# Graph attention, two layers: VectorE moves layer 0's sums out of PSUM and adds a scaled-down mean and weight in the same instruction

### What is the reference?

```python
h = jnp.maximum(_layernorm(x, axis=-1), 0.0)
h = jnp.einsum('bnf,of->bno', h, W)
e = leaky_relu(s_src[:, :, None] + s_dst[:, None, :])
e = jnp.where(adj == 0, NEG_INF, e)
alpha = softmax(e, axis=-1)
x = x + jnp.einsum('bij,bjo->bio', alpha, h)      # layer 0
...
x = x + layer1(x)                                 # four heads of 64 columns
```

### What was edited?

ScalarE's copy of accA to numA (event EA) is taken off ScalarE. VectorE does the move instead, with an addition of a row `little_mean` that holds 2^-100 times the mean in its 256 columns and 2^-100 in its weight column, spread over the four blocks. The event EA moves from behind the four A events of the last head to behind the first two groups of that head in the common order. A row without a neighbour then has the sum 2^-100 times the mean and the weight 2^-100, so that the division gives the mean; in other rows the addition is lost in rounding. X1 loses the four additions of the flagged mean (L1039), one of the two flags and the maximum with TINY.

```diff
             else:
-                events += [a[0], a[1], a[2], a[3]] + ea + [g[0], g[1]] + load
+                events += [a[0], a[1], a[2], a[3]] + [g[0], g[1]] + ea + load
                 events += [g[2], g[3]] + x1 + eb
...
-        work = [e for e in events if e[0] in ("A", "G", "X1", "X2", "X3")]
+        work = [e for e in events if e[0] in ("A", "EA", "G", "X1", "X2", "X3")]
...
+            pool.memset(little_mean[:, F:F + 1], LITTLE)
...
-                    elif e[0] == "EA":
-
-                        act.wait_ge(S["tile_free"], NJ * n + (RING + NJ))
-                        act.wait_ge(S["x1_ready"], n + 1)
-                        nc.scalar.activation(numA[:, :, :], accA[:, :, 0:F + 1], ACT.Copy)\
-                            .then_inc(S["a_moved"], 1)
...
-                        nc.vector.tensor_scalar(mean_h[0][:, :], misc_ps[:, 0:E0], 1.0 / N, None, ALU.mult)\
+                        nc.vector.tensor_scalar(little_mean[:, 0:F], misc_ps[:, 0:F], LITTLE / N, None, ALU.mult)\
...
+                    if e[0] == "EA":
+                        dve.wait_ge(S["tile_free"], NJ * n + (RING + NJ))
+                        dve.wait_ge(S["x1_ready"], n + 1)
+                        nc.vector.tensor_tensor(numA[:, :, :], accA[:, :, 0:F + 1],
+                                                little_mean[:, :].unsqueeze(1).to_broadcast([P, CH, F + 1]),
+                                                ALU.add).then_inc(S["a_moved"], 1)
+                        continue
...
                         dve.wait_ge(S["a_moved"], n1 + 2)
-                        nc.vector.tensor_scalar(alone_now[:, :], numA[:, :, F], 0.0, None, ALU.is_equal)
-                        nc.vector.tensor_scalar(alone[:, c1, :], numA[:, :, F], 0.0, None, ALU.is_equal)
-                        nc.vector.tensor_scalar(denA[:, :], numA[:, :, F], TINY, None, ALU.max)\
-                            .then_inc(S["a_den"], 1)
-                        dve.wait_ge(S["a_den"], n1 + 1)
-                        nc.vector.reciprocal(denA[:, :], denA[:, :]).then_inc(S["a_rec"], 1)
-                        xs = xb[:, n1 % XSLOTS, :, :]
-                        for k in range(CH):
-                            last = nc.vector.scalar_tensor_tensor(
-                                out=xs[:, k, :], in0=mean_h[0][:, 0:F], scalar=alone_now[:, k:k + 1],
-                                in1=xs[:, k, :], op0=ALU.mult, op1=ALU.add)
-                        last.then_inc(S["a_sum"], 1)
+                        nc.vector.tensor_scalar(alone[:, c1, :], numA[:, :, F], LITTLE, None, ALU.is_equal)
+                        nc.vector.reciprocal(denA[:, :], numA[:, :, F]).then_inc(S["a_rec"], 1)
                         continue
...
-                        dve.wait_ge(S["a_sum"], n1 + 1)
```

More of the change, by code:

```diff
@@ L43, in gat_two_layers @@
     TINY = 1.2e-38
+    LITTLE = 2.0 ** -100
     CHUNKS = B * NC
@@ L94, in vector_order @@
                     out_order += [e]
-            elif e[0] in ("X1", "X2", "X3"):
+            elif e[0] in ("EA", "X1", "X2", "X3"):
                 out_order += [e]
@@ L159, in gat_two_layers @@
         ident = sb("ident", [P, P])
-        mean_h = [sb("mean_h0", [P, E0]), sb("mean_h1", [P, E1])]
+        little_mean = sb("little_mean", [P, F + 1])
+        mean_h = sb("mean_h", [P, E1])
         ysum = sb("ysum", [P, 2, KC, NC])
@@ L169, in gat_two_layers @@
         minus_one = sb("minus_one", [P, CH])
-        alone_now = sb("alone_now", [P, CH])
         rstd = sb("rstd", [P, 2, NC, CH])
@@ L212, in gat_two_layers @@
             misc_done misc_used tile_ready tile_free c_ready c0_ready n_ready bits_ready bits_free
-            a_moved a_den a_rec a_sum x1_ready mean_added b_moved b_sum b_rec b_den x2_ready
+            a_moved a_rec x1_ready mean_added b_moved b_sum b_rec b_den x2_ready
             out_done rows_out rb_in0 rb_in1 rb_in2 rb_in3 rb_in4 rb_spread rb_made passed""".split()
@@ L913, in mean @@
                     if L == 0:
-                        nc.vector.tensor_scalar(mean_h[0][:, :], misc_ps[:, 0:E0], 1.0 / N, None, ALU.mult)\
+                        nc.vector.tensor_scalar(little_mean[:, 0:F], misc_ps[:, 0:F], LITTLE / N, None, ALU.mult)\
                             .then_inc(S["misc_used"], 1)
                     else:
-                        nc.vector.scalar_tensor_tensor(out=mean_h[1][:, :], in0=misc_ps[:, 0:E1], scalar=1.0 / N,
+                        nc.vector.scalar_tensor_tensor(out=mean_h[:, :], in0=misc_ps[:, 0:E1], scalar=1.0 / N,
                                                        in1=bias[:, :], op0=ALU.mult, op1=ALU.add)\
@@ L1020, in steps @@
                             last = nc.vector.scalar_tensor_tensor(
-                                out=xk, in0=mean_h[1][:, :].rearrange("p (h e) -> p h e", h=H)[:, :, 0:C],
+                                out=xk, in0=mean_h[:, :].rearrange("p (h e) -> p h e", h=H)[:, :, 0:C],
                                 scalar=alone[:, c, k:k + 1], in1=xk, op0=ALU.mult, op1=ALU.add)
```

### Where does the old version spend its time?

The page is one execution under the profiler, slowest core; times in us unless marked ns, Lnnn a source line. Parts: engine busy times, 40 slices in busy tenths (PEclk is TensorE's granted clock), DMA queues, the critical chain, the costliest instruction groups (busy, mean ns, idle before and its releaser), DMA issues. The chain is left out here.

```text
span 2472.0 us, 55957 instructions
## 1 busy us (share of the span) xinstructions
PE 2242.0 (91%) x22198; PEld 1997.5 (81%) x22198; DVE 1941.4 (79%) x3342; ACT 1570.3 (64%) x3162; POOL 971.0 (39%) x1293
## 2 busy tenths in 40 slices
PE   4998999989999899999999899998999989995776
PEld 3776988868887788878898698886888778884765
DVE  1558788788886888877888778878888688886997
ACT  4106666776665866667667666677666586664674
POOL 2111344514544154432544244451454415441466
PEclk9998999999999999999999899999999999998899
DMA  7761254324443144431443224442444314300110
GB/s 130 91 76 23 35 83 78 59 44 75 75 67 50 36 74 76 64 61 31 74 74 55 58 36 82 83 59 39 76 74 66 52 36 66 57 19 26 32 36 23
DMA packets 196580, 145.12 MB, mean 59 GB/s; under 512 B 142944, under 2 KB 144096, under 8 KB 196320
## 3 DMA queue, kind: packets, MB, share of 16 engines
q1 hardware_dynamic: 177888, 107.98, 18.3%
q0 software_dynamic: 18432, 33.56, 16.1%
HBM read 191.50 MB, written 50.66 MB: 98 GB/s over the span
## 5 line engine op out<-in xcount | busy, mean ns | idle before, releaser
L613 ACT ACTIVATE shared<-Rb,w 128x512 int8<-128x512 f32 x1728 | 1080.0, 721 | 333.2 <-DVE shared L1084 327.7
L802 PE MATMUL accA<-S,shared 128*128 128x257 f32 x4096 | 968.9, 389 | 37.0 <-DVE shared L1012 33.4
L802 PEld LDWEIGHTS accA<-S,shared 128*128 128x128 f32 x4096 | 768.0, 193 | 140.6 <-DVE shared L1012 40.9
L820 PE MATMUL accB<-Sw,shared 128*128 128x130 f16 x7680 | 749.0, 220 | 49.5 <-DVE shared L1088 45.4
L826 PE MATMUL accB<-Sv,shared 128*128 128x130 f16 x7680 | 749.4, 220 | 0.0
L1012 DVE SCALAR_TENSOR_TENSOR shared<-Rb,w,mask 128x512 f32<-128x512 f32 x512 | 446.1, 885 | 253.3 <-PE accA L802 239.2
L820 PEld LDWEIGHTS accB<-Sw,shared 128*128 128x128 fp8e4 x7680 | 521.1, 98 | 106.6 <-issue 75.0
L446 POOL TENSOR_TENSOR shared<-shared 128x520 f32<-128x520 f32 x128 | 165.3, 1291 | 953.3 <-ACT shared L658 940.4
L826 PEld LDWEIGHTS accB<-Sv,shared 128*128 128x128 fp8e4 x7680 | 514.6, 98 | 0.0
L1088 DVE TENSOR_TENSOR shared<-shared,mask 128x512 uint32<-128x512 uint32 x512 | 416.7, 814 | 10.4
L1084 DVE TENSOR_TENSOR shared<-shared,mask 128x512 uint32<-128x512 uint32 x432 | 324.6, 751 | 60.6 <-ACT shared L613 54.3
(11 more groups left out here) (97 smaller groups left out, 1669.0 us busy)
## 6 DMA issues: line engine op xcount, KB each, us to landing
Rb<-R_dram SPq DMA_DIRECT2D x152, 256.0 KB, 3.3
adj_bytes<-in_adj POOLq DMA_DIRECT2D x128, 256.0 KB, 5.3
xb<-in_x SPq DMA_DIRECT2D x32, 512.0 KB, 3.9
out<-xb SPq DMA_DIRECT2D x32, 512.0 KB, 2.8
mask<-adj_bytes SPq DMA_TRANSPOSE x128, 4.4
shared<-in_W SPq DMA_DIRECT2D x2, 256.0 KB, 3.0
R_dram<-R_rows SPq DMA_DIRECT2D x8, 32.0 KB, 1.8
a_cols<-in_a SPq DMA_DIRECT2D x8, 0.2 KB, 10.7
```

Of the source, the lines that this page charges most:

```text
L613: last = nc.scalar.activation(cmp[:, slot, jj // 2, of_pair(jj % 2, 0, CI)], Rb[:, h, :], ACT.Sign, bias=w[1][:, JG * g + jj, h:h + 1], sc ...
L802: last = nc.tensor.matmul(accA[:, k, 0:F + 1], tiles[:, j % RING, k * P:(k + 1) * P], S0[:, j, 0:F + 1], start=j == 0, stop=j == NJ - 1)
L820: nc.tensor.matmul(acc[:, bank, col:col + NP], bits[:, g % BRING, 1, jj // 2, of_pair(jj % 2, k * P, P)], Sw[:, j, h, :, :].rearrange("p a ...
```

### How long did it take before?

| What | Value |
|---|---|
| median of 3 runs | 2476.73 us (2473.46 to 2477.2) |
| the profiled execution | 2473.74 us, span 2472.0 us |
| TensorE (PE) busy | 2242.0 us, 91% |
| VectorE (DVE) busy | 1941.4 us, 79% |
| ScalarE (ACT) busy | 1570.3 us, 64% |
| GpSimd (POOL) busy | 971.0 us, 39% |
| mean granted TensorE clock | 0.972 |

### What happened to the run time?

The edit cost 1.4% of the run time.

The changed kernel takes 2510.55 us (median of 4 runs, 2509.31 to 2512.74) against 2476.97 us for the kernel before in the same runs (2473.46 to 2478.83). The ratio is 1.0135, with a 95% interval of 1.0122 to 1.0147: slower by 1.35%, or 33.6 us. The profiled execution took 2512.74 us with a span of 2510.9 us; its distance to the span before is 38.9 us, 5 us more than the medians differ.

The account below looks back on a forecast made before the run. TensorE sets the pace, held up by VectorE after chunk changes inside AB phases. 21 x 2.3 = 48 us, less 2 us for lighter contention, gave +46 us: 2523 us, range 2496 to 2541, slower with chance 0.85.

Parts of the forecast that it names:

- the delay per chunk change: At 21 chunk changes inside AB phases, TensorE was to start head 0's group 2 2.3 us later.
- the term of 48 us: Loss over the chunk changes inside AB phases: 21 x 2.3 = 48 us, which TensorE can't win back.
- By work alone VectorE gains about 1.5 us per chunk: On VectorE, 2.4 us of additions and about 0.3 us of small operations go; a move near 1.24 us comes.
- VectorE itself stands there for some 4.9 us: Before accA's move VectorE waits some 4.9 us, in which it formerly did work ahead for the next chunk.
- TensorE starts that group 2.3 us later: Head 0's group 2 after a chunk change: its mask ends at 2191.6 against 2189.27, delaying TensorE 2.3 us.
- The allowance of 2 us in all for lighter contention: In the stretch moved by the change, contention may be lighter; 2 us were taken off the whole loss.
- the old 1.08 us: TensorE's wait, before the change, for the last S mask of head 0's group 2 after a chunk change.
- At phase ends X1 to X3 start behind the move and two groups of masks, a us or so later per phase at most: At phase ends, X1 to X3 were to start at most a us or so later per phase.
- Phase A gets a little shorter: In phase A the change was to save a little time; no size was given.
- The strongest way to the other side: VectorE's slack absorbs the stall, shorter X1 removes 21 waits of 1.08 us: about 2455 us; over 0.2% faster had chance 0.09.

### Why was the prediction right in its direction and range, and where it was off?

The main cause of the measured 33.6 us is the place of VectorE's wait, not its work. In the changed kernel VectorE, whose instructions run in a fixed order, stands 4.86 us before the move of accA in every AB chunk, while two groups of layer 1's masks that TensorE needs next are unmade. With that wait alone, nothing moved, and the four additions of the flagged mean left out (rows without a neighbour then don't get the mean), the kernel took 2498.64 us where it took 2429.42 us without the wait: 69.2 us. With the same move behind all four groups, and the additions dropped as in the change, the kernel took 2449.1 us, 1.2% faster than before, and the wait was 0.95 us.

The account in medians: leaving out the four additions gives back 48.6 us; the wait takes 69.2 us; the move itself and what else tells the changed kernel from the one with the wait alone take 2510.55 - 2498.64 = 11.9 us. The sum is +32.5 us by construction, since each kernel is compared with the next; the 1 us to the measured +33.6 us lies between the two measurements of the kernel before, 2476.97 us and 2478.0 us. The terms are not free of TensorE's clock: over the run it was granted at 0.975 to 0.978 without the additions, at 0.970 to 0.971 with the wait and at 0.968 to 0.970 in the kernel before beside them. In the 21 chunk changes inside AB phases (from the end of one chunk's accA to the end of the next), where the profiled executions of these three had the full clock, the additions are worth 34.3 us and the wait 60.5 us.

The step of the forecast whose size was off is the delay per chunk change, put at 2.3 us: it was 1.64 us, so the term of 48 us measured 21 x 1.64 = 34.4 us. The time still fell into the range. What else changed between the two profiled executions nearly cancels: 5 us of half clock in the chunk changes, 3.7 us ahead of the first move and 1.2 us in phase A on one side, 5.4 us less across the phase changes on the other.

Point by point:

- "By work alone VectorE gains about 1.5 us per chunk": right in kind. VectorE's busy time fell by 52.4 us over 32 chunks, 1.6 us each. The move was put at 1.24 us from an instruction of like size in SBUF and took 1.228 us. The Trainium skill, VectorE: DVE Perf Modes, in its section on the TRN2 errata, gives 120 cycles plus one per element from PSUM at 0.96 GHz, an estimate of 1148 / 0.96 = 1196 ns; the trace is 3% above it.
- "VectorE itself stands there for some 4.9 us": 4.86 us in each of the 28 AB chunks.
- "TensorE starts that group 2.3 us later", and 21 x 2.3 = 48 us: a size that was off. The S mask of head 0's group 2 ended 17.1 us after accA was complete before, and 18.9 us after it in the changed kernel: 1.8 us later and not 2.3. The estimate took 20.9 us of VectorE's work minus what was dropped, with each instruction as long as before. The four additions of X2, which put the result into x, took 2.48 us there and 1.66 us in the changed kernel, and the first small operation of X1, just ahead of them, 1.09 us against 0.65 us. In exchange VectorE's second set of compares (C0) took 2.58 us, not 2.10 us. The allowance of 2 us in all for lighter contention was of the right sign and too small. Besides, the chunk change it read had a wait of 1.08 us, the shortest of the 21, whose mean is 1.23 us. The chunk changes grew by 1.64 us each where TensorE's clock stayed full, and by 1.89 us over all 21; half clock behind 7 of the stalls, about 5 us in all, had no term in the sum.
- Where TensorE would wait: forecast at group 2, in the place of the old 1.08 us. It first waits at group 1 (1.86 or 2.3 us), and at group 2 for 0.8 us or less.
- "At phase ends X1 to X3 start behind the move and two groups of masks, a us or so later per phase at most": the bound holds. The seven stretches across a phase change lost 5.4 us in all, but by the clock: TensorE was at half clock there for 92 us before and for 72 us after. Those with a granted clock of 0.94 took 116.5 to 116.7 us before and 116.9 to 117.1 us after (the first phase change apart); one with 0.96 took 115.4 us in both kernels. In the last six of them TensorE's first wait is 2.16 us long and comes 10.26 us after accA is complete in both kernels; it is for ScalarE's normalisation of the finished graph's first chunk, whose statistics (X3) stand three chunks earlier in the order, so X1 to X3 of the last chunk did not set it.
- "Phase A gets a little shorter": it did not. Its three chunk changes took 93.12 us in place of 91.92 us; the first had TensorE at half clock for 3.4 us, and the other two took 30.72 us each, against 30.56 to 30.80 us before. VectorE waits 5.52 us before the move there too.
- "The strongest way to the other side", a stall absorbed by VectorE's slack: its 25% of idle time lies ahead of tiles in other heads, mostly at places where it waits for TensorE (245.2 us at L1008), and not between the completion of accA and the next chunk's group 2, where VectorE works without a break before and after. But a time on the faster side was near: with the move two groups later in the order it is 2449.1 us, under the 2455 us named there.
- What the forecast did not have: the additions were worth 48.6 us, some of it by the clock, and not the 22 us of 21 listed waits at 1.08 us.

What differs around these instructions is GpSimd's work on layer 1's sums, which runs at another point of VectorE's order in the two kernels. From the changed kernel's trace (start, duration):

```profile
2218.68 0.85 POOL L451 TENSOR_TENSOR shared<-shared,R 128x260 f32<-128x260 f32 x1 [0.18 <-POOL shared L448]
...
2223.06 0.91 POOL L465 TENSOR_TENSOR xb<-xb,shared 128x256 f32<-128x256 f32 x1 [0.18 <-POOL shared L461]
```

From the kernel before, X2 and the end of GpSimd's chain:

```profile
2185.46 2.48 DVE L1050 SCALAR_TENSOR_TENSOR xb<-shared,denA,xb 128x256 f32<-128x256 f32 x4
...
2186.59 0.68 POOL L463 TENSOR_TENSOR xb<-xb,shared 128x256 f32<-128x256 f32 x1 [0.18 <-POOL shared L459]
```

In the changed kernel GpSimd's chain (L448 to L465) runs beside the second set of compares (2218.97 to 2221.55) and ends at 2223.97, before X2 starts at 2224.64. In the kernel before it ends at 2187.27 and covers most of X2 (2185.46 to 2187.94). In the kernel with the move two groups later and in the one with ScalarE's copy and no additions the chain ran beside X2 too, and X2 took 2.16 us in both. That VectorE is slower beside GpSimd is what these durations suggest; no run here removed GpSimd's work to prove it. The Trainium skill, SBUF — State Buffer, section "Who interferes with whom", says that a VectorE instruction with two SBUF inputs contends with a GpSimd instruction that reads SBUF. X2's additions are of that kind, and 2.48 against 1.66 us agrees with it.

### What carries over to other kernels?

An engine that works ahead for the bottleneck pays for a wait by what stands behind that wait in its order. Before giving such an engine a wait for the bottleneck's own result, look at what it does at that moment in the trace, and put the wait behind everything that the bottleneck will ask for next: here two groups' distance in the order turned 1.35% slower into 1.2% faster. And cost such a wait on its own with a kernel that has the wait and nothing else (its price then holds what the shift does to the other instructions too), since the busy shares (VectorE fell from 79% to 75%) point the wrong way.

### What did the runs show that I had not expected?

- The listed wait of TensorE understated what the late mask cost: 1.23 us on average per chunk change in the waits, 1.63 us in the chunk's length when it was gone. TensorE's busy time fell too, from 57.7 to 57.3 us.
- The half clock behind a stall comes in some chunks of the same pattern and not in others: behind 7 of the changed kernel's 11 stalls of 2.3 us, and behind none of its 10 of 1.86 us. In the first chunk of phase A the profiled execution of the changed kernel had TensorE at a granted clock of 0.50 from 63.8 to 69.5 us, and the first move started 3.69 us later than before, though at most 0.8 us of that stood at the end of the features stage (60.12 against 59.33 us for its last broadcast). The kernel with the move two groups later had a mean of 0.91 over its first chunk too (63.0 to 93.9 us). It is a part of why single executions of the two kernels differ by 5 us more than their medians.
- The profiled executions of all three slower kernels have a mean granted clock of 0.969 to 0.971, against 0.972 before, and so has the faster one with the later move (0.970): over the run the clock is a side effect, not the cause. Where it stands matters to single comparisons all the same: 20 us less at half clock in the stretches across a phase change made them 5.4 us shorter.
